# Sums of u ahead of the convolution's matmuls in TensorE's step of an LSTM and SSM kernel

### What does this kernel compute?

```python
def step(carry, xw_t):                       # LSTM, 512 steps
    a = xw_t + prev_h @ Wh                   # xw_t = x_t @ Wx + b, 4 gates of 512
    next_c = f * prev_c + i * g
    next_h = o * jnp.tanh(next_c)
...
x = x + lstm(x, cond, Wx, Wh, b)
conv = conv_b + sum(x_pad[:, k:k + L, :] * conv_w[k, 0] for k in range(8))
proj = conv @ Wp + bp                        # 512 -> 128
B_t, C_t = softplus(proj[..., :64]), tanh(proj[..., 64:])
u = x @ Ws + bs                              # 512 -> 64
state = decay * state + dt * b_t * u_t       # scan over the 512 steps
x = x + (C_t * state) @ Wo + bo
```

### Which lines change?

In TensorE's `beside(t)`, the sums of u of a piece are issued ahead of the convolution matmuls of that piece in the same step, for all steps before T; at t = T they stay behind them.

```diff
             def beside(t):
                 for i in range(NP):
+                    for k in range(KC):
+                        if u_when[i][k] == t < T:
+                            y_u(i, k)
                     for lo, hi, first, rate in conv_when[i]:
                         for j in due(t, first, rate, hi - lo):
                             conv(i, lo + j)
                     for k in range(KC):
-                        if u_when[i][k] == t:
+
+                        if u_when[i][k] == t == T:
                             y_u(i, k)
```

### Where does the old version spend its time?

One profiled execution on the slowest core, in us unless ns is written; L12 is line 12 of the kernel. 1 busy time (PEld: TensorE's weight loads), 2 busy tenths in 40 slices (PEclk: granted clock), 3 DMA queues, 4 the chain that ended last, 5 costly groups with the idle time before them and its releaser, 6 DMA issues.

```text
span 1893.7 us, 124428 instructions
## 1 busy us (share of the span) xinstructions
PE 1815.2 (96%) x52834; PEld 1414.6 (75%) x52834; DVE 1388.0 (73%) x7266; ACT 1121.6 (59%) x4565; POOL 337.7 (18%) x1544
## 2 busy tenths in 40 slices
PE   6988999999999999999999999999999999999997
PEld 3666777777777777777777777777777777788875
DVE  8787667777676777767777676777767777777776
ACT  5655565565655656566565555656566565656554
POOL 1111111111111111111111111111111111111111
PEclk9999999999999999999999999999999999999999
DMA  6111111111111211111111111111112111211110
GB/s 236 54 47 35 49 54 38 54 54 44 54 52 40 63 44 55 44 47 55 49 54 48 49 53 45 57 41 54 55 40 63 50 57 39 60 38 56 44 35 25
DMA packets 112292, 100.75 MB, mean 53 GB/s; under 512 B 20225, under 2 KB 86069, under 8 KB 110710
## 3 DMA queue, kind: packets, MB, share of 16 engines
q1 hardware_dynamic: 111448, 90.70, 15.8%
q10 hardware_dynamic: 288, 2.10, 0.3%
HBM read 50.77 MB, written 41.94 MB: 49 GB/s over the span
## 4 chain that ended last, share of the span: by engine, by line
PE 77%; DVE 9%; ACT 9%; issue 2%; POOL 2%; DMA 1%; SPq 0%; DVEq 0%; ACTq 0%
PE recA L561 28%; PE recB L568 18%; PE pw L520 14%; PE pbc L645 13%; ACT act L846 4%; DVE tr L969 4%; ACT recA L772 3%; DVE pre L978 2%; POOL h L487 2%; DVE hz L1004 1%; PE pu L618 1%; PE pw L504 1%; PE po L665 1%; ACT tc L861 1%; PE po L658 1%
## 5 line engine op out<-in xcount | busy, mean ns | idle before, releaser
L846 ACT ACTIVATE act<-pre 128x64 f32<-128x64 f32 (+1 forms) x1024 | 255.8, 250 | 714.8 <-DVE pre L978 708.2
L568 PE MATMUL recB<-whi,hz 128*32 128x128 f16 x16352 | 576.5, 219 | 0.0
L568 PE MATMUL recB<-wlo,hz 128*32 128x128 f16 x16352 | 576.5, 219 | 0.0
L561 PE MATMUL recA<-whi,hz 128*16 128x256 f16 x8176 | 515.1, 274 | 52.8 <-DVE hz L1004 45.0
L561 PE MATMUL recA<-wlo,hz 128*16 128x256 f16 x8176 | 512.0, 273 | 0.0
L568 PEld LDWEIGHTS recB<-whi,hz 128*32 128x32 f16 x16352 | 437.4, 97 | 9.5
L568 PEld LDWEIGHTS recB<-wlo,hz 128*32 128x32 f16 x16352 | 437.4, 97 | 2.2
L561 PEld LDWEIGHTS recA<-whi,hz 128*16 128x16 f16 x8176 | 199.9, 88 | 278.5 <-DVE hz L1004 259.3
L969 DVE STREAM_TRANSPOSE tr<-recA 128x256 f32<-128x256 f32 x512 | 229.9, 449 | 237.9 <-PE recA L561 236.8
L645 PE MATMUL pbc<-yt,wpk 128*128 128x256 f32 (+1 forms) x1216 | 332.8, 381 | 0.0
L487 POOL TENSOR_TENSOR h<-osc,tc 128x16 f32<-128x16 f32 x1024 | 226.7, 221 | 450.0 <-ACT tc L861 450.0
(11 more groups left out here) (162 smaller groups left out, 2122.1 us busy)
## 6 DMA issues: line engine op xcount, KB each, us to landing
xw_rows<-xs SPq DMA_DIRECT2D x128, 256.0 KB, 2.3
seed<-xw_rows SPq DMA_DIRECT2D x1008, 32.0 KB, 2.0
xn<-in_x_dram SPq DMA_DIRECT2D x32, 256.0 KB
out_dram<-ot SPq DMA_DIRECT2D x32, 256.0 KB, 3.2
seed<-in_L_cond_Wh_dram ACTq DMA_DIRECT2D x2, 1024.0 KB, 6.5
wpk<-in_L_cond_Wh_dram SPq DMA_DIRECT2D x2, 1024.0 KB, 12.2
wlo<-in_L_cond_Wx_dram SPq DMA_DIRECT2D x2, 1024.0 KB, 13.6
xs<-in_L_cond_Wx_dram SPq DMA_DIRECT2D x1, 1024.0 KB, 10.0
```

What stands on the lines that cost most here:

```text
L561: ins = pe.matmul(rec[0][32 * j:32 * j + 2 * NB, 0:256].rearrange("p (c f) -> p c f", c=2), h[:, 2 * NB:4 * NB], w[:, k, :, :].rearrange(" ...
L568: ins = pe.matmul(rec[1][32 * j:32 * j + 32, 0:128], h[:, 2 * NB * (1 - c):2 * NB * (1 - c) + 32], w[:, k, 4 * (2 + c) + j, :], start=Fals ...
L846: act_eng.activation(act[q][:, q:G, :].rearrange("p g n -> p (g n)"), pre[q][:, q:G, :, :].rearrange("p g c b -> p (g c b)"), ACT.Tanh, sc ...
```

### How fast was the old version?

| What | Value |
|---|---|
| time, median of 3 (lowest to highest) | 1898.25 us (1895.62 to 1898.38) |
| the profiled execution's own time, its span | 1895.59 us, 1893.7 us |
| TensorE matmul busy | 1815.2 us (96%) |
| TensorE weight load busy | 1414.6 us (75%) |
| VectorE, ScalarE, GpSimd busy | 1388.0, 1121.6, 337.7 us |
| granted TensorE clock, mean | 0.997 |
| chain that ended last: TensorE, VectorE, ScalarE | 77%, 9%, 9% |
| recA idle before it, of that released by VectorE's hz | 52.8 us, 45.0 us (104 times) |
| weight load of u (L618), idle before it, put down to "issue" | 17.3 us in 52 times |
| a step where recA waited for hz: hz starts, recA starts | 301.63, 301.86 us |
| recA's starts in three such steps | 301.86, 305.39, 308.93 us |
| recA's starts around four steps with u (second block) | 369.00, 372.80, 376.56, 380.26, 383.99 us |
| the same in the first block | 255.53, 259.33, 262.87, 266.40, 270.06 us |

### Did it help?

The edit hardly moved the run time (-0.42%).

The changed kernel takes 1888.74 us (median of 6 runs, 1886.45 to 1890.20). The kernel before, run beside it, takes 1895.98 us (median of 6 runs, 1894.44 to 1898.38). The ratio is 0.9958 with a 95% interval of 0.9946 to 0.9970, that is 7.2 us less, with 5.7 to 10.2 us inside the interval. The profiled execution took 1886.45 us with a span of 1884.6 us, against 1893.7 us before; the granted clock is 0.998 against 0.997.

The account below looks back on a forecast made before the run. TensorE was taken to bound the kernel where the change acts. Savings of 8 us (eleven blocks), 0.3 us (first block) and 1 to 2 us (last four pieces), about 9.5 us, gave 1888.7 us, range 1885 to 1894.

Parts of the forecast that it names:

- TensorE's own work held the path in steps with u: Steps with a sum of u: recA starts 0.50 us after hz, 0.23 when really waiting; about 0.27 us is TensorE's own work.
- going from recB to u costs what going from recB to the convolution does: TensorE, changed order: the step from recB to u was assumed to cost what recB to the convolution does now.
- The rival: recB to u drains the array like convolution to u: 64 steps grow some 0.06 us, 1902 us; chance of slower 0.03.
- the term of 0.37 us from u to pw: TensorE with u ahead: 0.37 us from u to the convolution, as now from u to the first pw.
- The eleven blocks behind the first: Four steps each near 3.75 us against 3.53 when hz decides: about 0.18 times 44, 8 us saved.
- The first block: One step near 3.75 us; 0.3 us saved in all with its other steps.
- The last four pieces: Saving of 1 to 2 us, since some of their steps wait for hz anyway.
- The sum of 9.5 us: Whole kernel: the eleven blocks, the first block and the last four pieces together save about 9.5 us.

### Why was the prediction right?

The forecast was 1888.7 us, because TensorE would change between weights of different widths less often, which would save 0.20 us in most of 64 steps. The measured time is 1888.74 us, and the kernel is 7.2 us faster than before (5.7 to 10.2 us).

The main cause: TensorE loses 0.20 us when it goes from the convolution's 128-column weights to u's 64-column weights, and with u ahead of the convolution that change is gone from the step. Between the recurrence's last matmuls (recB, weights 32 columns wide) and its next ones (recA, 16 wide) three changes of width are left of four. In the kernel before, the convolution's start was 0.63 us ahead of u's, and u's weight load sat idle for 0.33 us; in a step without u the convolution starts 0.77 us ahead of the second matmul of the input projection (pw, 128 wide). The first pw takes 0.34 us of that by its distance in the step with u, which leaves 0.43 us for a convolution among matmuls of its own width, so 0.20 us were the price of the change. With the change made, u, the convolution and the first pw take 1.14 us up to the second pw, where they took 1.34. The idle time ahead of u's weight loads that no engine accounts for, 17.3 us in 52 recorded cases, is gone. The runs showed that it is the width and not the place: with u padded to 128 columns in its old place the kernel took 1892.12 us against 1896.55, although the weights loaded for u are twice as wide; with that padded u in the new place it took 1891.27 us, so the order did nothing; and with the 64-wide u at the end of the step, far from recB, it took 1889.10 us, the same gain as with the change. In that last run u's weight load still sat idle, but the idle time ahead of recA's load shrank from 0.37 to 0.17 us: there too three changes are left of four. With one half of u on each side of the convolution, which has the dear change back and one change more, it took 1917.28 us. The length of the matmuls is not fully ruled out: padding u also made each of its matmuls 256 columns long instead of 128, and no run changes the width alone. Against it stands that recA, 256 columns long and 16 wide, has 0.37 us of idle weight load ahead of it too, behind the 128-wide pw, put down to no engine in the run with one half on each side.

The Trainium skill says in TensorEngine Tiling (Array Packing), section Tiling Modes, Key Properties, that changing the tiling mode, and not just the tile, drains TensorE. The traces here agree, and give the price: 0.20 us beyond a convolution's own 0.43 us. Between the 16-wide and the 32-wide matmuls of the recurrence there is no such price: their starts are 0.11 us apart from recA to recB and 0.06 us apart from recB to recA, the distances that they keep among themselves. From 32 to 64 columns the starts do lie further apart, by about as much as from 32 to 128: 0.16 us from recB to u and 0.15 us from recB to the convolution, where the starts of recB's own groups are 0.06 us apart.

Point by point:

- That TensorE's own work held the path in steps with u was right. The new state (hz) and recA, which needs it, were 0.50 us apart; a step in which recA really waits for hz has 0.23 us, and after the change it is 0.30 us.
- That going from recB to u costs what going from recB to the convolution does was assumed without a row. It is 0.16 us from recB to u after the change (starts at 369.43 and 369.59) and 0.15 us from recB to the convolution before it (370.74 and 370.89). The rival, that TensorE would lose as much from recB to u as it did from the convolution to u (0.63 us from start to start), did not come, and the kernel was not slower.
- That the term of 0.37 us from u to pw would hold from u to the convolution was right to the hundredth.
- The eleven blocks behind the first were put at 8 us, 0.18 us in each of 44 steps; step by step they gave 7.1 us. Four of their 44 steps gained nothing and two more 0.03 us. The four waited longer elsewhere: the second half of recA waited for the second half of hz. In one of them hz to hz takes 3.87 us before and after: recA's first half starts 0.20 us sooner, but VectorE's second hz waits 0.46 us for GpSimd's product, and the second half of recA starts 1.14 us after the first hz in both kernels.
- The first block was put at 0.3 us and gave 0.2. The last four pieces were put at 1 to 2 us and gave 1.1: ten of their sixteen steps gained 0.01 us or nothing, among them all four of the first and all four of the last of these pieces, where hz comes every 3.53 us and more in both kernels.
- The sum of 9.5 us was 1 us above the 8.5 us that the steps of one pair of traces show. The median fell by 7.2 us; 8.5 lies within its interval, and what makes up the rest is not shown. That the point forecast was met to 0.04 us is luck: the gain was put 2.3 us too high, and it was taken from a median of 1898.25 us in three runs, 2.3 us above the 1895.98 of six runs.

### What carries over to other kernels?

Where small matmuls of differing width share TensorE, count the changes of weight width in the order of issue, and put an odd width where the width changes anyway, not between two matmuls of one width. The trace can show such a change as idle weight load put down to "issue", with no engine to wait for, and a gap from start to start that is longer than between equal widths. The idle time by itself is not the loss: with the 64-wide u at the end of the step 19.5 us of it stand ahead of u, and the kernel is as fast as with u ahead of the convolution. Here it was one change fewer that paid. The gain counts only in steps where TensorE, and not the recurrence's own chain, sets the next start: here 45 of 64.

### What was not expected of the hardware?

Two 64-wide matmul groups on the two halves of the columns cost no more than one: both halves together put the next wide matmul 0.37 us behind their start, and one half alone 0.36 us. With one half on each side of the convolution, each was expected to take 0.3 us and took 0.36 to 0.37; with the convolution's 0.63 us to the second half that is 0.36 us more per step than before, where 0.23 were expected, and the kernel lost 20.7 us. The same page of the Trainium skill, TensorEngine Tiling (Array Packing), Key Properties, says that different tiles can run weight loads and matmuls in parallel, and this trace agrees.

Padding u to 128 columns, weights twice as wide for the same sums, made the kernel 4.4 us faster (ratio 0.9973, 0.9963 to 0.9984), since it takes both changes of width beside u out; it is still 0.06 us per step behind the 64-wide u in the better place (1.20 against 1.14 us).
